# Casts issued in two bundles, and a last feed-forward chunk whose second tile is projected down at the end

## The edit

In the projection steps two casts are issued per step from step 11 on (before: in steps 13 to 16), which makes 20 casts there instead of 16. The remaining 12 casts of attention are issued in two bundles, five behind the store of tile 2 and seven behind that of tile 6, and the three copies of x tiles follow them (two and one) instead of standing at tiles 0, 1 and 2.

In the last feed-forward chunk (tiles 14 and 15) gelu writes its result into the place of the up weights that were just used, the down projections of tile 14 run in the steps, and those of tile 15 all follow behind the last step. Tile 14 gets its own statistics, and its four pieces are normalized while tile 15 is projected; the last four PSUM results of tile 15 are copied by ScalarE. In the steps of this chunk the last two pieces of chunk 6 are normalized by VectorE (`fin_6`). The loads of the residual for the last chunk (`xql`) are issued as soon as the last transposes have landed.

```diff
                     elif 7 <= s < 19:
-                        for _i in range(2 if 13 <= s < 17 else 1):
+                        for _i in range(2 if 11 <= s else 1):
                             cast_ud(nud)
...
+                UD_AT = {2: 5, 6: 7}
+                XC_AT = {2: (0, 1), 6: (2,)}
...
-                    if t < 3:
-                        g.dma_start(out=xc_hh[t], in_=x_h[(t + 13) * 128:(t + 14) * 128, :]
-                                    ).then_inc(s_xc.h, 16)
-                    for _i in range(2):
-                        if t >= 2 and nud < 32:
-                            cast_ud(nud)
-                            nud += 1
                     if t >= 1:
                         pow_x(t - 1)
                     store_x1(t)
+                    for _i in range(UD_AT.get(t, 0)):
+                        cast_ud(nud)
+                        nud += 1
+                    for i in XC_AT.get(t, ()):
+                        g.dma_start(out=xc_hh[i], in_=x_h[(i + 13) * 128:(i + 14) * 128, :]
+                                    ).then_inc(s_xc.h, 16)
...
-                sy.wait_ge(s_dn.h, 112 + 8)
+                for b in range(4):
+                    sy.wait_ge(s_h2T[b].h, 32 * 8)
                 for j in range(8):
                     t, lo = piece(7, j)
                     sy.dma_start(out=xql[j][:], in_=x1_hh[t][:, lo:lo + 1024]
...
+                        if gp >= 112:
+                            n = 112 + gi // 2
+                            if gi % 2 == 0:
+                                tn.wait_ge(s_fe.h, n - 3)
+                            for mt in range(8):
+                                i = tn.matmul(ps_f[n % 4][:, gi % 2, :], up_sb[gi][:, 0, mt, :],
+                                              dn_sb[gi][:, mt, :], start=(mt == 0), stop=(mt == 7))
+                            if gi % 2 == 1:
+                                i.then_inc(s_dn.h, 1)
+                            continue
...
+                for gi in range(16):
+                    n = 120 + gi // 2
+                    if gi % 2 == 0:
+                        tn.wait_ge(s_fe.h, n - 3)
+                    for mt in range(8):
+                        i = tn.matmul(ps_f[n % 4][:, gi % 2, :], up_sb[gi][:, 1, mt, :],
+                                      dn_sb[gi][:, mt, :], start=(mt == 0), stop=(mt == 7))
+                    if gi % 2 == 1:
                         i.then_inc(s_dn.h, 1)
...
                 def gelu(gg, h):
                     s.wait_ge(s_up.h, 2 * gg + h + 1)
+                    if gg >= 112:
+                        s.activation(up_sb[gg - 112][:, :, 4 * h:4 * h + 4, :],
+                                     ps_m[h][:].rearrange("p m (k n) -> p k m n", k=2),
+                                     AF.Gelu).then_inc(s_gel.h, 1)
+                        return
...
-                    if cn >= 1 and gi in FIN_AT:
+                    if cn >= 1 and gi in FIN_AT and (cn < 7 or gi < 11):
                         fin(cn - 1, FIN_AT.index(gi))
-                for j in range(8):
+                for j in range(4):
+                    fin(7, j)
+                for n in range(124, 128):
+                    p = n - 120
+                    s.wait_ge(s_dn.h, n + 1)
+                    s.activation(f_raw[:, 1, p * 512:(p + 1) * 512],
+                                 ps_f[n % 4][:].rearrange("p a m -> p (a m)"),
+                                 AF.Identity).then_inc(s_fea.h, 1)
+                for j in range(4, 8):
                     fin(7, j)
...
+                def f_out_half(n):
+                    k, p = divmod(n - 112, 8)
+                    v.wait_ge(s_dn.h, n + 1)
+                    if p % 2 == 0:
+                        v.wait_ge(s_fin.h, 48 + 4 * k + p // 2 + 1)
+                    v.tensor_copy(f_raw[:, k, p * 512:(p + 1) * 512],
+                                  ps_f[n % 4][:].rearrange("p a m -> p (a m)")).then_inc(s_fe.h, 1)
...
+                def fin_6(j):
+                    t, lo = piece(6, j)
+                    n = 48 + j
+                    v.wait_ge(s_cc.h, 7)
+                    v.wait_ge(s_os[n % 4].h, 16 * (n // 4))
+                    v.wait_ge(s_fin.h, n)
+                    v.tensor_scalar(out=ob[n % 4][:], in0=f_raw[:, t % 2, lo:lo + 1024],
+                                    scalar1=rstd4[:, t:t + 1], scalar2=cc4[:, t:t + 1],
+                                    op0=ALU.mult, op1=ALU.add).then_inc(s_fin.h, 1)
...
-                for gg in range(128):
+                for gg in range(112):
...
+                for gi in range(16):
+                    if gi % 2 == 1:
+                        f_out_half(112 + gi // 2)
+                        f_stats_half(112 + gi // 2)
+                    if gi in FIN_AT:
+                        if gi >= 11:
+                            fin_6(FIN_AT.index(gi))
+                        add(6, FIN_AT.index(gi))
+                f_norm_half(0, False)
+                f_out_half(120)
+                f_norm_half(0, True)
+                f_stats_half(120)
+                f_out_half(121)
+                f_stats_half(121)
+                for j in range(2):
+                    add(7, j)
+                    f_out_half(122 + j)
+                    f_stats_half(122 + j)
+                for j in range(2, 4):
+                    add(7, j)
+                    f_stats_half(122 + j)
+                f_stats_half(126)
+                f_stats_half(127)
+                f_norm_half(1, False)
+                f_norm_half(1, True)
+                for j in range(4, 8):
                     add(7, j)
```

More of the change, by code:

```diff
@@ L69, in blocks_after @@
             out += [(14 + m // 2, m % 2 * 2), (14 + m // 2, m % 2 * 2 + 1)]
[L70 to L74, removed]
+        elif m >= M7:
+            out.append((12, m - M7))
+    if j == 20 and m <= M5:
+        out.append((12, 2 + m))
+    if j == 20 and M5 <= m <= M3:
         out.append((13, m - M5))
@@ L101, with piece @@
 Q_IN += [(3, 1)] * 2 + [(4, 1)] * 2 + [(0, 2)] * 2 + [(2, 1)] * 2 + [(0, 3)] * 2
+def piece(cn, j):
+    if cn < 6:
+        return 2 * cn + j % 2, j // 2 * 1024
+    return 2 * cn + j // 4, j % 4 * 1024
 def moved(t, b=3):
@@ L211, in build_program @@
              (R + 24 * KB if i < 2 else slot(AT_AT + 1)) + 4 * (i % 2) * KB) for i in range(4)]
-    obl = [sb(f"obl{i}", [128, 1024], F32, (slot(V_AT) if i < 4 else XB) + i % 4 * 4 * KB)
-           for i in range(8)]
+    obl = [sb(f"obl{i}", [128, 1024], F32, slot(KT_AT[0]) + i * 4 * KB) for i in range(4)] + ob
     xq = [sb(f"xq{i}", [128, 1024], BF16, M + 256 + i * 2 * KB) for i in range(2)]
-    xql = [sb(f"xql{i}", [128, 1024], BF16, slot(WO_AT[i // 4]) + i % 4 * 2 * KB) for i in range(8)]
+    xql = [sb(f"xql{i}", [128, 1024], BF16, (B if i < 4 else slot(AT_AT)) + i % 4 * 2 * KB) for i in range(8)]
     at = [M + 6400]
@@ L362, in build_program @@
         s_fe = sem("f_out")
+        s_fea = sem("f_out_by_scalar")
         s_bn4 = sem("bn4")
@@ L535, in _ @@
                     store_x1(t)
+                    for _i in range(UD_AT.get(t, 0)):
[4 more added lines that the diff above has]
+                                    ).then_inc(s_xc.h, 16)
                 assert nud == 32
                 pow_x(T - 1)
-                def piece(cn, j):
-                    t = 2 * cn + j % 2
-                    return t, (j // 2) * 1024
                 def load_xq(cn, j):
@@ L549, in load_xq @@
                                 ).then_inc(s_xq[n % 2].h, 16)
-                for cn in range(8):
+                for cn in range(7):
                     g.wait_ge(s_mv4.h, cn + 1)
@@ L554, in _ @@
                                     in1=cst[:, 2:4], op=ALU.pow).then_inc(s_r4.h, 1)
-                    if cn < 7:
-                        load_xq(cn, 0)
-                        load_xq(cn, 1)
-                        for j in range(8):
[L559 to L565, removed]
+                    load_xq(cn, 0)
+                    load_xq(cn, 1)
+                    for j in range(8):
+                        t, lo = piece(cn, j)
+                        n = 8 * cn + j
+                        g.wait_ge(s_add.h, n + 1)
+                        g.dma_start(out=out_h[t * 128:(t + 1) * 128, lo:lo + 1024],
+                                    in_=ob[n % 4][:]).then_inc(s_os[n % 4].h, 16)
+                        if j + 2 < 8:
+                            load_xq(cn, j + 2)
+                for k in range(2):
+                    g.wait_ge(s_mv4.h, 8 + k)
+                    g.tensor_tensor(out=rstd4[:, 14 + k:15 + k], in0=ve4[:, k:k + 1],
+                                    in1=cst[:, 2:3], op=ALU.pow).then_inc(s_r4.h, 1)
             @blk.sync
@@ L1158, in fin @@
                 def fin(cn, j):
-                    t = 2 * cn + j % 2
-                    lo = (j // 2) * 1024
+                    t, lo = piece(cn, j)
                     n = 8 * cn + j
-                    if j == 0:
+                    if cn < 7 and j == 0:
```

(32 more changed lines are left out.)

## What the kernel has to compute

```python
x = x + _layernorm(_L0_attn_ref(_layernorm(x, axis=-1), L0_attn_Wqkv, L0_attn_bqkv, L0_attn_Wo, L0_attn_bo), axis=-1)
x = x + _layernorm(_L0_ffn_ref(_layernorm(x, axis=-1), L0_ffn_up, L0_ffn_down, L0_ffn_perm), axis=-1)
...
        t = jnp.einsum('bhd,hdm->bhm', t, up)
        t = jax.nn.gelu(t, approximate=False)
        t = jnp.einsum('bhm,hmd->bhd', t, down)
```

## Where the time went without the edit

| what | us |
|---|---|
| time, median of 3 runs (lowest to highest) | 1620.54 (1618.01 to 1620.86) |
| the profiled execution's own time | 1613.26 |
| its span on the slowest core (all cores: 1599.3 to 1611.7) | 1611.7 |
| TensorE busy with matmuls | 1536.9 (95% of the span) |
| VectorE, ScalarE, GpSimd busy | 857.0, 653.1, 205.6 |
| last matmul ends | 1592.4 |
| one feed-forward step, from one up projection to the next (1541.56 to 1545.06) | 3.50 |

### One profiled run, no edit

One profiled execution on the slowest core, in us unless ns is written; L12 is line 12 of the kernel. 1 busy time (PEld: TensorE's weight loads), 2 busy tenths in 40 slices (PEclk: granted clock), 3 DMA queues, 4 the chain that ended last, 5 costly groups with the idle time before them and its releaser, 6 DMA issues.

```text
span 1611.7 us, 32287 instructions; the slowest of 8 cores (1599.3 to 1611.7 us)
## 1 busy us (share of the span) xinstructions
PE 1536.9 (95%) x12246; PEld 1182.6 (73%) x12288; DVE 857.0 (53%) x1424; ACT 653.1 (41%) x820; POOL 205.6 (13%) x371
## 2 busy tenths in 40 slices
PE   2889999998999999999999999989999999999995
PEld 2778999887888888854444444434688888888884
DVE  6575666674634434331562633727546656655655
ACT  3331322114010111121452443524767777776775
POOL 4100101010101111010010111101001111211110
PEclk8989999999999999999999999999999999999997
DMA  9995798988698885699376994988976668767755
GB/s 140 165 166 88 122 147 156 174 142 147 116 161 117 132 131 92 124 190 171 79 130 114 182 159 82 199 181 253 308 246 173 185 190 173 211 188 197 182 128 212
DMA packets 156070, 260.10 MB, mean 161 GB/s; under 512 B 99760, under 2 KB 107952, under 8 KB 144304
## 3 DMA queue, kind: packets, MB, share of 16 engines
q0 software_dynamic: 42640, 175.13, 58.2%
q1 hardware_dynamic: 113280, 82.90, 20.9%
HBM read 284.21 MB, written 80.74 MB: 226 GB/s over the span
## 4 chain that ended last, share of the span: by engine, by line
PE 84%; DMA 9%; DVE 3%; issue 2%; ACT 1%; POOL 0%; DVEq 0%; POOLq 0%; ACTq 0%; SPq 0%
PE bank L813 31%; PE ps_f L974 14%; PE ps_m L960 14%; PE ps_p L906 9%; PE ps_p L891 7%; PE ps_s L861 6%; DMA xb<-x 4%; DMA x_scr<-u 2%; DMA u<-x 2%; PE ps_g L771 2%; PE ps_t L745 1%; DMA xh<-h_scr 1%; DMA fb<-wk 1%; DVE pb L1434 1%; DVE obl L1588 1%
## 5 line engine op out<-in xcount | busy, mean ns | idle before, releaser
L813 PE MATMUL bank<-A,fb 128*128 128x256 bf16 x2816 | 317.9, 273 | 1.5 <-DVE A L1238 1.5
L813 PEld LDWEIGHTS bank<-A,fb 128*128 128x128 bf16 x2816 | 275.7, 98 | 34.0 <-issue 1.7
L1155 ACT ACTIVATE midT<-ps_m 128x1024 bf16<-128x1024 f32 x256 | 248.0, 1020 | 117.0 <-PE ps_m L960 116.7
L960 PE MATMUL ps_m<-h2T,ud_sb 128*128 128x256 bf16 x2048 | 244.5, 273 | 0.5 <-ACT midT L1155 0.5
L974 PE MATMUL ps_f<-ud_sb,midT 128*128 128x256 bf16 x2048 | 244.3, 273 | 0.0
L813 PE MATMUL bank<-S,fb 128*128 128x256 bf16 x2112 | 242.3, 273 | 1.1 <-ACT sd L1031 1.1
L906 PE MATMUL ps_p<-wo_sb,oT 128*128 128x512 bf16 x1004 | 222.9, 380 | 6.7 <-DVE pb L1434 5.7
L813 PEld LDWEIGHTS bank<-S,fb 128*128 128x128 bf16 x2112 | 205.3, 98 | 24.6 <-issue 1.4
L960 PEld LDWEIGHTS ps_m<-h2T,ud_sb 128*128 128x128 bf16 x2048 | 200.1, 98 | 24.4 <-issue 0.8
L974 PEld LDWEIGHTS ps_f<-ud_sb,midT 128*128 128x128 bf16 x2048 | 200.3, 98 | 23.2
L906 PEld LDWEIGHTS ps_p<-wo_sb,oT 128*128 128x128 bf16 x1024 | 100.2, 98 | 127.4 <-issue 7.3
(11 more groups left out here) (108 smaller groups left out, 1420.2 us busy)
## 6 DMA issues: line engine op xcount, KB each, us to landing
out<-ob POOLq DMA_DIRECT2D x56, 512.0 KB, 4.3
fb<-wk POOLq DMA_DIRECT2D x32, 512.0 KB, 10.7
fb<-wv POOLq DMA_DIRECT2D x32, 512.0 KB, 9.0
x_scr<-u POOLq DMA_DIRECT2D x16, 1024.0 KB, 16.5
xf<-x_scr SPq DMA_DIRECT2D x16, 1024.0 KB, 6.8
ud_sb<-ud_scr SPq DMA_DIRECT2D x16, 1024.0 KB, 20.1
xq<-x_scr POOLq DMA_DIRECT2D x56, 256.0 KB, 5.7
u<-x POOLq DMA_DIRECT2D x13, 1024.0 KB, 13.8
```

Source lines behind the costliest of these rows:

```text
L813: i = tn.matmul(to, b_form(s, m)[:, ct, :], a_form(un, m)[:, ct, :], start=(fresh and ct == 0), stop=(ct == 15), skip_group_check=not fresh)
L960: i = tn.matmul(ps_m[h][:, mi, :], up_sb[gi][:, kt, mt, :], h2T[:, 2 * gi + kt, :], start=(kt == 0), stop=(kt == 1))
L1155: s.activation(midT[gg % 2][:, 4 * h:4 * h + 4, :], ps_m[h][:], AF.Gelu).then_inc(s_gel.h, 1)
```

## A guess before measuring

TensorE was taken to set the pace up to the tail, a VectorE and ScalarE chain. 1620.5 - 4.5 (attention) - 5.4 (tail) + 2.5 (TensorE, last chunk) = 1613.1 us; range 1606 to 1619.5 us.

## On the chip

Slower: a run takes 1.8% more time than it did.

The kernel became slower: 1649.60 us (median of 4 runs, 1637.63 to 1660.13) against 1619.66 us (1618.01 to 1620.86), a ratio of 1.0183 with a 95% interval of 1.0104 to 1.0262. That is some 30 us more where 7.5 us less had been forecast. The runs also scatter more than before (22 us instead of 3), and so do the cores of one execution: 1602.0 to 1635.7 us, where they lay between 1599.3 and 1611.7 us. The time is that of the slowest core, so the spread alone costs.

The account below looks back on a forecast made before the run.

Parts of the forecast that it names:

- The late loads of u would vanish: Attention: with casts bundled, later loads of u run free of casts, so TensorE's waits for VectorE shrink; 4.5 us off.
- The bundles cost nothing: Attention: two cast bundles, issued near 839 and 952 us, fall into stretches with DMA shares 0.68 and 0.47; no loss counted.
- The strongest way to the other side: Attention loses 3 us to late u loads, ScalarE's last-chunk backlog costs 6 us; about 1624 us; chance of slower 0.11.
- The last chunk: Last feed-forward chunk and tail: four of eight pieces and one statistic move earlier, 5.4 us off; TensorE loses 2.5 us.
- one of two statistics: Tail: one of two statistics comes ahead of TensorE's end, 0.8 us of the 5.4 us off.

## Review

### Why the prediction was wrong

The main cause: the two bundles of casts and copies (4.5 MB written each) were still under way when the first transpose of `probs` (the softmax weights) of a chunk of four tiles, a DMA transfer that SyncE issues, went out some 35 us later. Beside them it advanced one small packet for each packet of GpSimd's queue (44 of each from 883 to 889 us), and on the cores that lost most it landed after 26 to 42 us, where at most 15.4 us had been seen before. The scores after it cost nothing while it lands within 18.3 us (TensorE has 20.6 us of other work, and the exponential between landing and scores takes 2.3 us); TensorE waited for the rest, 19 to 25 us in all on four of the eight cores, and ran at a lower clock after each stall (32 score matmuls in 9.89 instead of 7.07 us). With the bundles alone undone the kernel took 1614.06 us instead of 1649.60; with only the copies taken out of the bundles, 1611.46 us.

- *The late loads of u would vanish, 4.5 us off.* Right: TensorE's waits for VectorE in attention, 5.7 us before on the slowest core, are gone, and 6.0 us on the core that is slowest now.
- *The bundles cost nothing, since they fall into stretches with DMA shares of 0.68 and 0.47.* This step failed. A free share says that the bytes fit in the end, not when one transfer among them lands. The prediction never asked what else must land in those stretches. There are two transposes with a deadline, issued at 867.6 and 979.7 us in the kernel before (875.8 and 997.0 us after). Their deadline could have been read: one `probs` buffer, and from the transpose's issue 20.5 us until the next scores, less 2.3 us for the exponential. The bundle's own length could have been set against it, by estimate: 113 GB/s at a share of 0.68 is about 166 GB/s at full share, so 4.5 MB need 27 us even alone, and u's load and the store of x1 ahead of it about 6 us each, 39 us in all. That says that the bundle is still under way when the transpose is issued 35 us after it; it does not give the size of the loss, as the bundles took 41 to 53 us and a short overlap cost nothing.
- *The strongest way to the other side: the first bundle overruns and makes loads of u late, 3 us.* It did overrun, but what held TensorE was the transpose, in both bundles, and the waits were six to eight times as long (19 to 25 us on four cores).
- *Nothing was set down for the four extra casts in the projection steps.* They do cost: with only the bundles undone TensorE was idle 6.0 us from 420 to 560 us on the slowest core, with all casts as before 1.4 us. The time did not show it (1614.06 and 1615.62 us, intervals overlapping); fewer late loads of u in attention go the other way (waits of 4.4 us against 7.5 us on these cores).
- *The last chunk: 5.4 us off in the tail, 2.5 us lost by TensorE.* Right in mechanism and nearly in size. From the last matmul to the end 19.4 us became 13.1 (6.3 off), and from the point where chunk 6's statistics are ready to the last matmul 50.0 us became 53.05 (3.0 lost). The net is 3.0 to 3.5 us, where 2.9 were forecast. (Of the 0.8 us set down for one of two statistics, the row of 1.29 us for two shows 0.65.)

So the sum of 1613 us was close to what the change is worth without the one step that failed: 1611.46 us with the copies out of the bundles. That is partly luck: the extra casts cost some 4.6 us of TensorE's time in the projection steps that the sum does not hold, and a later set of transposes of x tile 12, of which it does not speak either, goes with 2.4 us gained on core 0.

Two rivals fell. With GpSimd waiting for each transfer before the next, the same bytes moved and the transposes landed in at most 13.5 us, so it was the backlog and not the amount that the stretch has to move. (That kernel still took 1644.27 us in its one run, since GpSimd, held up, computed a value late that VectorE needs.) With the copies ahead of the casts, or cut to the casts' row length, the loss stayed (1645.28 us or more, and 1641.91 us), so it was neither their place nor their shape.

What stays open: in the worst cases the transpose landed 16 to 26 us after the last transfer of the bundle had landed. The next load of u, issued about 13 us behind the transpose, was under way by then and was slow too (31.2 us in one case instead of about 10). The traces of the change and of its kernels with copies taken out, ahead or in halves hold 64 first transposes behind a bundle, and they fall into two groups. Where the bundle's last transfer landed within 14.8 us of the transpose's issue (33), the transpose followed it by 0.7 to 3.2 us. Where that took longer (31), it followed by 1.7 to 29.9 us, and all waits of scores lie there. That would fit a load of u that takes its turns with the transpose's remaining packets, but whether the two hinder each other was not tried: with one transfer at a time the load, too, came late, 23 to 33 us behind the transpose.

### What to carry to other kernels

Before moving background transfers into a quiet stretch, list the transfers with a deadline that are issued in it, and for each its slack: how long the engines can run on without it. A bundle is free as long as the landing stays inside that slack (15.1 us inside 18.3 cost nothing, 26.1 cost 7.8 us), and the landing can rise steeply once the bundle lasts a little longer, so a small cut in the bundle can take away the whole loss. And a wait put on the engine that issues the transfers holds up whatever else that engine computes.

### What the runs showed of the hardware

The length of a bundle on GpSimd's queue decided how long a transfer on SyncE's queue took: 7.5 and 6.6 us on one core with one transfer at a time, 26.1 and 31.6 us behind a whole bundle. From 883 to 889 us 44 packets of each queue went, 0.98 MB of GpSimd's and 0.01 MB of SyncE's, while the same transpose alone moved its 2080 packets in 4.3 us. The Trainium skill, "DMA: Bandwidth & Descriptors", section "Queues, rings and completion order", says that each engine goes round-robin between its queue rows and changes after a packet. The trace agrees, with 44 packets against 44. So here a transfer of many small packets waits out a backlog of large ones, turn by turn. No run here shows why some transposes landed up to 29.9 us behind the bundle's end.

Also new to me: issuing such a transpose took SyncE's queue 15.9 us instead of about 1.9 us while the first bundle was under way (behind the second it took 1.8 us, so this alone is not the delay), and the same program came out between 1602.0 and 1635.7 us on the eight cores of one execution, where the two cores without a wait for `probs` took 1602.0 and 1606.8 us.
